# Layer 2 attention: where the next head group's queries are transposed

## The diff under test

In every group, the transposes of the next group's queries come right behind the value sums (`attend`) and ahead of the second score part. Before, they came behind the third score part (first and second group of a batch) or between the second and third turned score part (third and fourth group). ScalarE's copies of the transposed queries are set in the matching order.

```diff
@@ tensor, slot0
                 if before:
                     attend(i - 1, 3)
+                turn_queries(i, 1)
                 score(i, 0, 1)
                 values(i, 0)
                 values(i, 1)
                 score(i, 0, 2)
                 if after:
                     turn_hn(i + 1)
-                turn_queries(i, 1)
                 turn_maxima(i, 0)
@@ tensor, slot1
                 attend(i, 0)
+                turn_queries(i, 2)
                 score(i, 1, 1)
...
                 score(i, 1, 2)
-                turn_queries(i, 2)
                 future_values(i, 1)
                 turn_maxima(i, 1)
@@ tensor, slot2
                 attend(i, 1)
+                turn_queries(i, 3)
                 score(i, 2, 1)
...
                 score_turned_part(i, 2, 1)
-                turn_queries(i, 3)
                 if after:
                     future_keys(i + 1, 5)
                 score_turned_part(i, 2, 2)
@@ tensor, slot3
                 attend(i, 2)
+                if after:
+                    turn_queries(i + 1, 0)
                 score(i, 3, 1)
...
                 score_turned_part(i, 3, 1)
                 if after:
                     future_keys(i + 1, 7)
-                    turn_queries(i + 1, 0)
                 score_turned_part(i, 3, 2)
@@ scalar, slot0
                     group_rows(i - 1, 3)
+                turned_queries_out(i, 1)
                 values_out(i, 0)
                 values_out(i, 1)
                 if after:
                     hn_out(i + 1)
-                turned_queries_out(i, 1)
                 maxima_out(i, 0)
@@ scalar, slot1
+                turned_queries_out(i, 2)
                 if after:
                     keys_out(i + 1, 0)
                 future_values_out(i, 0)
-                turned_queries_out(i, 2)
                 future_values_out(i, 1)
@@ scalar, slot2
                 group_rows(i, 1)
+                turned_queries_out(i, 3)
...
                 exponents(i, 2, 1)
-                turned_queries_out(i, 3)
                 exponents(i, 2, 2)
@@ scalar, slot3
                 group_rows(i, 2)
                 if after:
+                    turned_queries_out(i + 1, 0)
                     keys_out(i + 1, 2)
...
                 future_exponents(i)
-                if after:
-                    turned_queries_out(i + 1, 0)
                 exponents(i, 3, 2)
```

## The program it belongs to

```python
qkvf = h @ W_qkvf.T
q, k, v, f = split into 16 heads of 16
attn = einsum('bhtd,bhsd->bhts', q, k) * hs ** -0.5
full_attn = causal part of attn, with 4 future scores behind the diagonal
sm = softmax(full_attn)
causal_x = einsum('bhts,bhsd->bhtd', sm_causal, v)
future_x = einsum('bhtf,bhtfd->bhtd', unpadded_future, v_future)
new_x = (causal_x + future_x) ... @ W_proj.T
```

## Where the time went without the edit

| | before |
|---|---|
| median of 3 runs | 3384.73 us |
| profiled execution | 3387.29 us, span 3385.6 us |
| PE busy | 2997.4 us (89%) |
| DVE busy | 2114.3 us (62%) |
| ACT busy | 1393.9 us (41%) |
| POOL busy | 1392.1 us (41%) |
| plain scores of layer 2 (L2020) | 1024 matmuls, 132.8 us |
| row maxima of layer 2 (L2316) | 512, 248.8 us, idle before 128.8 us |

### Profiler output for the unedited kernel

The page is one execution under the profiler, slowest core; times in us unless marked ns, Lnnn a source line. Parts: engine busy times, 40 slices in busy tenths (PEclk is TensorE's granted clock), DMA queues, the critical chain, the costliest instruction groups (busy, mean ns, idle before and its releaser), DMA issues. The chain is left out here.

```text
span 3385.6 us, 46451 instructions
## 1 busy us (share of the span) xinstructions
PE 2997.4 (89%) x14629; PEld 1823.0 (54%) x14629; DVE 2114.3 (62%) x6568; ACT 1393.9 (41%) x3126; POOL 1392.1 (41%) x981
## 2 busy tenths in 40 slices
PE   7858995999599997999999999689999669999998
PEld 4426773666355554455555544465666445555554
DVE  4659998997444434467676664522222477888886
ACT  4425664544276662344444433122332333344331
POOL 1436200555254541122222212143005599999992
PEclk9879997999799998999999998899999879999998
DMA  5576653332400001000000000322223200000000
GB/s 178 187 268 212 187 152 119 109 104 88 139 1 1 1 1 44 7 7 14 20 20 20 20 13 13 134 72 78 88 86 94 81 0 7 7 7 7 7 7 13
DMA packets 138092, 221.08 MB, mean 65 GB/s; under 512 B 12800, under 2 KB 106240, under 8 KB 137088
## 3 DMA queue, kind: packets, MB, share of 16 engines
q1 hardware_dynamic: 99040, 146.92, 13.2%
q0 software_dynamic: 18432, 50.36, 4.7%
q10 hardware_dynamic: 20384, 20.84, 1.8%
HBM read 107.45 MB, written 110.62 MB: 64 GB/s over the span
## 5 line engine op out<-in xcount | busy, mean ns | idle before, releaser
L2316 DVE CUSTOM_DVE_ANT_0 a_ps_s<-a_ps_s,a_hide_row,a_fmax 128x384 f32<-128x384 f32 (+3 forms) x512 | 248.8, 554 | 128.8 <-PE a_ps_s L2020 128.8
L3615 POOL TENSOR_TENSOR c_prod<-c_q,c_k 128x2048 f32<-128x2048 f32 x64 | 286.9, 4510 | 38.0 <-DVE c_y L3675 22.7
L3615 POOL TENSOR_TENSOR c_prod<-c_att,c_v 128x2048 f32<-128x2048 f32 x64 | 286.7, 4507 | 17.6 <-DVE c_y L3675 17.6
L2228 POOL TENSOR_SCALAR_AFFINE_SELECT a_probs<-a_probs 128x512 f32<-128x512 f32 x128 | 79.9, 636 | 468.5 <-ACT a_probs L2511 468.5
L1521 POOL TENSOR_TENSOR a_probs<-a_probs,a_causal 128x512 f32<-128x512 f32 (+1 forms) x96 | 157.5, 1649 | 203.1 <-ACT a_probs L1750 203.1
L1750 ACT ACTIVATE a_probs<-a_ps_s 128x512 f32<-128x512 f32 (+1 forms) x384 | 171.1, 536 | 112.1 <-PE a_ps_s L1390 112.0
L3449 PE MATMUL c_side<-c_w_e,c_h2T 128*128 128x512 f32 x448 | 212.6, 632 | 1.2 <-DVEq L3822 1.2
L2511 ACT ACTIVATE a_probs<-a_ps_s 128x512 f32<-128x512 f32 (+1 forms) x384 | 171.3, 535 | 74.4 <-PE a_ps_s L2042 73.7
L703 PE MATMUL p_side<-p_w_expert,p_sortedT 128*128 x636 | 169.6, 390 | 0.0
L2899 POOL DMA_INDIRECT b_rows<-y_scratch,b_slot_int x64 | 63.0, 984 | 239.3 <-issue 239.3
L3675 DVE TENSOR_REDUCE c_att<-c_prod 128x128 f32<-128x2048 f32 x64 | 143.4, 2277 | 22.5 <-POOL c_prod L3615 22.4
(11 more groups left out here) (508 smaller groups left out, 7257.2 us busy)
## 6 DMA issues: line engine op xcount, KB each, us to landing
p_sorted_in<-sorted_scratch SPq DMA_DIRECT2D x39, 512.0 KB
y_scratch<-p_y_out SPq DMA_DIRECT2D x39, 512.0 KB
sorted_scratch<-all_zero ACTq DMA_DIRECT2D x1, 12160.0 KB, 57.7
sorted_scratch<-all_zero SPq DMA_DIRECT2D x1, 9088.0 KB, 30.8
b_sorted_in<-sorted_scratch SPq DMA_DIRECT2D x17, 512.0 KB, 4.6
y_scratch<-b_y_out SPq DMA_DIRECT2D x17, 512.0 KB, 3.2
sorted_scratch<-all_zero ACTq DMA_DIRECT2D x1, 8192.0 KB, 32.0
all_x_res<-x SPq DMA_DIRECT2D x8, 512.0 KB, 4.9
```

What stands on the lines that cost most here:

```text
L2316: last = nc.vector.tensor_tensor_reduce(out=there, in0=there, in1=hide_row[:, (TT - 1 - t) * P:], scale=HD ** -0.5, scalar=fmax[i % 2][:, ...
L3615: nc.gpsimd.tensor_tensor(out, left[:, heads].broadcast_to([P, HALF, HEADS, HD]), right.broadcast_to([P, HALF, HEADS, HD]), ALU.mult).then ...
```

## Measured

Change in run time: +0.51%.

The changed kernel takes 3402.41 us, the median of 5 runs (3401.1 to 3404.56), against 3384.73 us for the kernel before, which stays its median with two more runs (3384.42 to 3387.42 over five). The ratio is 1.0051, with a 95% interval of 1.0037 to 1.0066: the change makes the kernel slower, by 17.7 us.

A forecast was written before the change was run, and what follows sets the result against it. The prediction took TensorE to bound layer 2's attention, with short waits for VectorE's row maxima and ScalarE's exponentials. It summed 3384.7 + 2.4 (second groups) + 0.5 (last batch) = 3387.6 us and predicted 3387.5 us, range 3378 to 3396.

The forecast's parts named there:

- The change keeps that work and shifts it, so only waits can change: Layer 2's attention: four transposes of a group's queries, about 0.5 us of TensorE's stream, only move; only waits can change.
- First group of a batch, 0 us: Transposes fill about 0.5 us of the second score part's pacing; TensorE's 0.38 us wait where they leave grows: 0 us.
- Second group, +0.3 us a batch: Third score part starts about 0.5 us later, so TensorE waits about 0.3 us more for turned maxima; eight batches: +2.4 us.
- Third and fourth groups, net 0: About 0.5 us goes in after the value sums and 0.5 us comes out between the turned score parts: net 0.
- Last batch, perhaps +0.5 us: First group of the last batch, where VectorE has no normalisation to come late from: perhaps +0.5 us.
- The strongest way to the faster side: Transposes fill 0.5 us of real waits before the second score part in all 32 groups: up to 16 us less, 3369 us.

## Looking back

### Why the prediction was wrong

The prediction was 3387.5 us, with a range from 3378 to 3396 us; the time is 3402.4 us, against 3384.7 us for the kernel before.

The main cause of the loss is a collision between VectorE and GpSimd at the turn from one batch to the next. Taking the transposes and their copy out of the end of the fourth group lets that group's last exponentials end 0.45 us earlier against VectorE's normalisation, and with them GpSimd's weighing of the future values starts earlier against it, 0.86 us behind it in place of 1.19 us. Two of the normalisation's four instructions are then blocked for a whole weighing instruction each, where one was: 5.09 us in place of 3.38 us. It stands ahead of the next batch's first maxima, so TensorE waits, and then its clock falls to 1.2 GHz: in all six first groups of batches 1 to 6, where it fell in two before. Against the kernel before, moving the fourth group's transposes and their copy alone gave a ratio of 1.0068; all the change but that gave 0.9987; the whole change with the weighing started behind the normalisation gave 0.9961, and that later start without the change 0.9983.

Point by point:

- "The change keeps that work and shifts it, so only waits can change" held in part. The instruction counts are the same, but the lower clock, which is no wait, carries 6.8 us of the loss. And the prediction looked only at waits of TensorE, while the one that grew most begins on VectorE.
- First group of a batch, 0 us, because VectorE's lateness paces its second score part whatever stands ahead of it. The edit inside the group is indeed worth 0: with the fourth group's part undone the first groups took 23.5 us, like most of them before. The step that failed is taking this lateness as given. It came from one blocked normalisation instruction, and the change made it two: 2.14 us for each of six batches, 12.8 us. The lower clock came on top in four first groups that had not had it, 1.69 us each, 6.8 us. Together that is the measured 19.6 us.
- Second group, +0.3 us a batch because its second score part was "not paced" at 1.81 us, so that the third part and its maxima would come 0.5 us later. It was paced: behind the transposes the same matmuls take 1.22 us and end where they did. The transposes cost nothing there, the third part came no later, and the group gained 0.25 us. The size was loose as well: maxima that the prediction has end near 1678.1 us, against turned maxima that start at 1677.95 us in the trace of before, make a wait of about 0.15 us and not 0.3 us.
- Third and fourth groups, net 0, since 0.5 us goes in at one place and comes out at another. Putting the transposes in was free there too, for the same reason, and taking them out paid: 0.39 and 0.44 us. That ScalarE's exponentials do not set TensorE's pace at that place was true and beside the point: they set when GpSimd starts.
- Last batch, perhaps +0.5 us. Up to its last group it took 1.7 us longer, at a lower granted clock in its first group (0.80 against 0.85). With the later weighing and without the change it took 1.8 us longer too, so the runs do not show that this is the change's doing.
- The strongest way to the faster side, transposes that fill real waits, was the right mechanism for three groups of four, at 1.08 us a batch together and not 0.5 us in each group. It showed as 5.9 us once the later weighing had taken the collision out of both kernels: 3374.69 us with the change, 3380.6 us without it.

The sign was there in the trace of before: four normalisation instructions took 3.38 us in this place and 1.38 us elsewhere in the same batch, one of them 2.09 us, as long as the GpSimd instruction beside it. A term for "what else starts earlier when the exponentials end earlier" was missing from the sum.

A normalisation instruction takes 0.40 us by itself, and 2.09 to 2.11 us where it starts 0.10 us behind a weighing instruction of about 2.04 us: it is held for the whole of that instruction and not slowed in part. The Trainium skill states this on the page "SBUF — State Buffer", in the section "Who interferes with whom": "Whoever issues first gets the shared pair for the whole instruction; the other fully blocks (not throttle)", of GpSimd and those VectorE instructions that use the second pair of SBUF ports, with tensor_scalar among those that can. The trace agrees, by the numbers above. The runs do not show which port it is.

What stays open: why the clock fell in two of six first groups before and in none with the fourth group's part undone, where VectorE comes as late. The 1.4 us by which the two spans differ outside the stretch from the attention's first group to its last were not followed up. The 2.6 us between the difference of the medians (17.7 us) and that of the spans (15.1 us) lie in the profiled execution of the kernel before: it took 3387.29 us, 2.6 us above its median.

### What to carry to other kernels

Ask of every moved piece of work which other engine now starts earlier, and what that start will meet; here 0.4 us gained at the end of one group cost 2 to 4 us at the start of the next. When the same instruction takes five times as long in one place as in another, name what runs beside it before you take its end as fixed. A start that is too early can be held by one wait: holding GpSimd's weighing until VectorE was past its normalisation brought the changed kernel from 0.5% above the old one to 0.4% below it.

### What the runs showed of the hardware

- A VectorE tensor_scalar of 128x256 fp32 that takes 0.40 us took 2.09 to 2.11 us when it started behind a GpSimd tensor_tensor of 2.04 us, and 0.72 us beside a GpSimd affine_select of 0.67 to 0.78 us. Behind the weighing each blocked instruction waits for one whole instruction of GpSimd, so the loss comes in steps: the four took 1.69 us with none of them blocked so, 3.38 us with one and 5.09 us with two. A shift of 0.33 us cost 1.7 us.
- The row maxima, which read scores in PSUM and one tile in SBUF, took 0.75 us beside the weighing and 0.76 us without it: they were not blocked.
- TensorE's clock fell to 1.2 GHz behind a score part that waited for VectorE piece by piece, though by the records TensorE was busy for 24.82 of 25.20 us and 25.34 of 27.34 us of such groups. A fall cost 1.69 us on the 16 value matmuls that it met. It fell in all six first groups of batches 1 to 6 with two instructions blocked, in two of six or none with one, and in none with the maxima in time. The Trainium skill, "TensorE: Matmul & The Clock Gate", section "What's actually happening", has a gate that lets all pulses of the clock through or half of them, by how busy TensorE has been. The trace agrees on the two levels: the granted clock is 1.00 over whole groups and 0.50 inside a fall, and 16 matmuls that take 3.72 us at that level took 5.41 us where a fall met them. What sets off a fall no run here isolates.
